# One core: the product with the base weights by eight float32 matmuls per tile instead of twenty-four float32r matmuls on high and low halves

## The chip, the cores and the metric

One core of one Trainium2 chip. The metric is the device time of one execution in microseconds, the median of several runs.

## What is computed

`x` is (128, 32, 512) float32: 128 samples of 32 channels. A small network on `cond_128` (two gelu layers, softmax over K = 8) gives each sample a 32 x 32 channel mixing matrix and a bias. The mixed rows go through a linear layer with 512 x 512 base weights and through a mixture of eight LoRA experts of rank 8, of which the two best by gate count; `x` is added.

```python
att = softmax(gelu(gelu(cond @ W0 + b0) @ W1 + b1) @ W2 + b2)
agg_w = einsum('bk,koi->boi', att, weight); agg_b = att @ bias_k
xf = (einsum('boi,bih->boh', agg_w, x) + agg_b[:, :, None]).reshape(-1, 512)
probs = softmax(xf @ gate_W.T); w, sel = top_k(probs, 2); w = w / sum(w)
h = einsum('td,erd->ter', xf, A) * (dense(w, sel)[:, :, None] * 2.0)
out = x + xf @ W_base.T + einsum('ter,eor->to', h, B)
```

## The kernel before

The 4096 rows are 32 tiles of 128 rows (four samples each). All tensors are float32; `P` is 128, `C` = 4 chunks of 128 along the contraction, `HALF` is 256, `GA` = 72 the 64 LoRA and 8 gate columns, `WIDE` = 584. Weights are prepared at the start: TensorE transposes a block of `w_base` (`turn_w`, L526), ScalarE copies it from PSUM rounded to float32r (`w_hi`, L278), and VectorE subtracts the copy from the PSUM value to get the low half (`w_lo`, L377). `gate_w` and `lora_a` go the same way into columns 512 to 583 (L322, L427). The same is done with `lora_b` (`bT_hi`, `bT_lo`).

Each engine runs its own program; semaphores are the only order between them. Per tile t:

- TensorE, `step` (L633): the product of the right half and the gate, 328 columns, into bank `OB` (`base`, L586), which ends with `ga_done`; the transpose of the previous tile's gated LoRA values (`turn_hs`, L607), for which it waits on `hs_ready`; two thirds of the product of the left half, 256 columns, into bank `OA`; the four LoRA matmuls of the previous tile (`lora`, L597), for which it waits on `hsT_ready`; the last third; then the channel mix of tile t+2 (`mix`, L578), which is float32. Ahead of the right product it waits for `half_ready` of tile t-2, ahead of the left one for `out_ready` of tile t-2.
- `base` computes y_hi w_hi + y_hi w_lo + y_lo w_hi in float32r: three terms of four chunks, for each of the two halves, 24 matmuls per tile.
- ScalarE, `step` (L348): transposed LoRA values of t-1 to SBUF (L334), the exp of the gate (L353), and `yhi(t + 2)`, the mixed rows from PSUM to float32r (L328).
- VectorE, `step` (L498): `choose(t)` (L441), eight small instructions in a chain, after `ga_done`; `finish(t-1)` (L477), the output's two halves from PSUM plus `xb`, after `lora_done`; `scale(t)` (L460), which ends in `hs_parts` (L475) and `hs_ready`; then `ylo(t + 2)` (L430), the low half of the mixed rows.
- GpSimd, `step` (L246): `xb` = x plus the bias's part of the output, two passes of 128x512.
- SP: stores tile t-1 after `out_ready`, loads x of tile t+4 after the mix and `xb` of tile t.

In the last two tiles there is no mix, and one third instead of two thirds of the left product goes ahead of LoRA. At the start the mixing matrices are spread from PSUM into `agg_bd` by ScalarE (L312) and VectorE (L421); TensorE's left product of tile 0 is followed by mix(2), which needs all of them. L540, L543, L548 and L549 are the float32 matmuls of the small network, L624 and L629 those that sum the weights' rows, all at the start.

Of the kernel before, what the change touches and what calls it, by code (L numbers as in the profile page):

```python
# [5 lines left out]
def adaln_moe_ffn_kernel(nc, x, cond, w0, b0, w1, b1, w2, b2, mix_w, mix_b, w_base, gate_w, lora_a, lora_b, out):  # L6
# [11 lines left out]
    f32, f32r = mybir.dt.float32, mybir.dt.float32r  # L18
    ALU = mybir.AluOpType
    ACT = mybir.ActivationFunctionType  # L20
    AX = mybir.AxisListType

    P = 128
    BATCH, CH, D = x.shape
# [3 lines left out]
    GA = ER + E  # L28
    SPT = P // CH
    TILES = BATCH // SPT  # L30
    C = D // P
# [4 lines left out]
    HALF = D // 2  # L36
    WIDE = D + GA
# [9 lines left out]
    with ctx:  # L47
        def sb(name, shape, dt=f32):
            return ctx.enter_context(nc.sbuf_tensor(name, shape, dt))

        def sem(name):
            return ctx.enter_context(nc.semaphore(name))
# [30 lines left out]
        w_nat = sb("w_nat", [P, C, D])  # L83
        wT_hi = sb("wT_hi", [P, C, WIDE], f32r)
        wT_lo = sb("wT_lo", [P, C, WIDE], f32r)
        ga_nat = sb("ga_nat", [GA, D])
# [9 lines left out]
        xb_part = sb("xb_part", [P, 2, D])  # L96
        y_hi = sb("y_hi", [P, 2, C, P], f32r)
        y_lo = sb("y_lo", [P, 2, C, P], f32r)
        ga = sb("ga", [P, GA + 6])
# [14 lines left out]
        ps = ctx.enter_context(nc.psum_tensor("ps", [P, 8, 512], f32))  # L114
# [4 lines left out]
        YT, HT, OA, OB = 0, 2, 4, 6  # L119
        WT = (2, 3, 6, 7)  # L120
# [15 lines left out]
        att_ready, attT_ps, attT_ready = sem("att_ready"), sem("attT_ps"), sem("attT_ready")  # L136
        wT_ps, w_hi_ready, w_lo_ready = sem("wT_ps"), sem("w_hi_ready"), sem("w_lo_ready")
        gaT_ps, ga_hi_ready, ga_lo_ready = sem("gaT_ps"), sem("ga_hi_ready"), sem("ga_lo_ready")
        b_copied, bT_ps, b_hi_ready, b_lo_ready = sem("b_copied"), sem("bT_ps"), sem("b_hi_ready"), sem("b_lo_ready")
# [9 lines left out]
        mixed = sem("mixed")  # L149
        yhi_ready, ylo_ready = sem("yhi_ready"), sem("ylo_ready")  # L150
        ga_done = sem("ga_done")
# [121 lines left out]
        def _(act):  # L273
# [3 lines left out]

            def w_hi(a):  # L278

                act.wait_ge(wT_ps, a + 1)  # L280
                nc.scalar.activation(wT_hi[:, :, a * P:(a + 1) * P],
                                     ps[:, WT[a], :].rearrange("p (c n) -> p c n", c=C), ACT.Copy).then_inc(w_hi_ready, 1)

# [9 lines left out]
                                 accum_out=att_sum[:]).then_inc(att_exp_ready, 1)  # L293
            w_hi(0)
            w_hi(1)

            def w_row_sums(a):
# [6 lines left out]
            w_row_sums(1)  # L304
            w_hi(2)
            act.wait_ge(bd_zeroed, 2)
# [7 lines left out]
            spread(FIRST)  # L314
            w_hi(3)

            act.wait_ge(aggb_ps, 1)
            for s in range(SPT):
                nc.scalar.copy(agg_b[s * CH:(s + 1) * CH, :], ps[0:CH, 3, 0:BATCH]
                               .rearrange("p (t s) -> p s t", s=SPT)[:, s]).then_inc(aggb_ready, 1)  # L320
            act.wait_ge(gaT_ps, 1)
            nc.scalar.activation(wT_hi[:, :, D:WIDE], ps[:, 2, 0:C * GA].rearrange("p (c n) -> p c n", c=C),  # L322
                                 ACT.Copy).then_inc(ga_hi_ready, 1)

            def yhi(t, k):

                act.wait_ge(mixed, t + 1)
                nc.scalar.activation(y_hi[:, k % 2], ps[:, YT + k % 2, :].rearrange("p (c n) -> p c n", c=C),  # L328
                                     ACT.Copy).then_inc(yhi_ready, 1)

# [4 lines left out]

            yhi(0, 0)
            w_row_sums(2)
            w_row_sums(3)
            spread(OTHERS)
            yhi(1, 1)  # L340
            act.wait_ge(bT_ps, 1)
# [6 lines left out]
            def step(t, k, first, last):  # L348
                if not first:
                    copy_hsT(t - 1, (k - 1) % SLOTS)  # L350

                act.wait_ge(gap_ready, t + 1)
                nc.scalar.activation(gap_exp[:, k % 2], gap[:, k % 2], ACT.Exp).then_inc(gap_exp_ready, 1)  # L353
                if not last:
                    yhi(t + 2, k)

# [11 lines left out]
        def _(dve):  # L368
# [6 lines left out]
            nc.vector.memset(agg_bd[:, half // 2:half], 0.0).then_inc(bd_zeroed, 1)  # L375

            def w_lo(a):  # L377
                dve.wait_ge(w_hi_ready, a + 1)
                cols = slice(a * P, (a + 1) * P)
                nc.vector.tensor_tensor(wT_lo[:, :, cols], ps[:, WT[a], :].rearrange("p (c n) -> p c n", c=C),  # L380
                                        wT_hi[:, :, cols].bitcast(f32), ALU.subtract).then_inc(w_lo_ready, 1)


# [28 lines left out]
            nc.vector.tensor_copy(attT[:], ps[:, 0, 0:BATCH]).then_inc(attT_ready, 1)  # L412
            w_lo(0)
            w_lo(1)
            dve.wait_ge(bd_zeroed, 2)
            dve.wait_ge(aggT_ps, 1)

            def spread(tiles):
                for o in (0, 1):
                    for dst, src in agg_pieces(o, tiles):  # L420
                        nc.vector.tensor_copy(dst, src).then_inc(agg_by_dve, 1)  # L421

            spread(FIRST)
            w_lo(2)
            w_lo(3)
            dve.wait_ge(ga_hi_ready, 1)
            nc.vector.tensor_tensor(wT_lo[:, :, D:WIDE], ps[:, 2, 0:C * GA].rearrange("p (c n) -> p c n", c=C),  # L427
                                    wT_hi[:, :, D:WIDE].bitcast(f32), ALU.subtract).then_inc(ga_lo_ready, 1)

            def ylo(t, k):  # L430

                dve.wait_ge(yhi_ready, t + 1)
                nc.vector.tensor_tensor(y_lo[:, k % 2], ps[:, YT + k % 2, :].rearrange("p (c n) -> p c n", c=C),  # L433
                                        y_hi[:, k % 2].bitcast(f32), ALU.subtract).then_inc(ylo_ready, 1)

# [52 lines left out]

            ylo(0, 0)
            spread(OTHERS)  # L490
            ylo(1, 1)
            dve.wait_ge(b_hi_ready, 1)
# [5 lines left out]
            def step(t, k, turn, first, last, peeled):  # L498
                choose(t, k)
                if last and k == SLOTS - 1:  # L500

                    scale(t, k)
                if not first:
                    back = 1 if k == 0 else 0
                    finish(t - 1, (k - 1) % SLOTS, turn - back, peeled)
                if not (last and k == SLOTS - 1):
                    scale(t, k)
                if not last:
                    ylo(t + 2, k)

# [14 lines left out]
        def _(pe):  # L525
            def turn_w(a):  # L526

                pe.wait_ge(w_in[a], 16)
                for c in range(C):
# [20 lines left out]
                             stop=True).then_inc(logits_ps, 1)  # L550
# [10 lines left out]
            for j in range(BLOCKS):  # L561
                last = nc.tensor.matmul(ps[:, 4 + j // 4, (j % 4) * P:(j % 4 + 1) * P],
                                        mix_parts[:, j * OPB:(j + 1) * OPB].rearrange("p o i -> p (o i)"), attT[:],
                                        start=True, stop=True)
            last.then_inc(aggT_ps, 1)
            turn_w(3)
            pe.wait_ge(ga_in, 32)
            pe.wait_ge(w_lo_ready, 1)
            for c in range(C):
                last = nc.tensor.transpose(ps[:, 2, c * GA:(c + 1) * GA], ga_nat[:, c * P:(c + 1) * P],  # L570
                                           ident[0:GA, 0:GA])
            last.then_inc(gaT_ps, 1)
            pe.wait_ge(mixb_ready, 1)
            pe.wait_ge(w_lo_ready, 2)
            nc.tensor.matmul(ps[0:CH, 3, 0:BATCH], mix_parts[:, CH], attT[:],
# [9 lines left out]

            def base(t, k, out, cols, terms=range(3)):  # L586

                for term in terms:
                    if term == 2:
                        pe.wait_ge(ylo_ready, t + 1)  # L590
                    y, w = (y_lo if term == 2 else y_hi), (wT_lo if term == 1 else wT_hi)
                    for c in range(C):
                        last = nc.tensor.matmul(out, y[:, k % 2, c], w[:, c, cols], start=(term == 0 and c == 0),  # L593
                                                stop=(term == 2 and c == C - 1))
                return last
# [37 lines left out]
            def step(t, k, turn, first, last, peeled):  # L633

                if first:
                    pe.wait_ge(w_lo_ready, C)
                    pe.wait_ge(ga_lo_ready, 1)
                pe.wait_ge(yhi_ready, t + 1)
                if peeled and not first:
                    pe.wait_ge(b_lo_ready, 1)  # L640
                if not peeled:
                    pe.wait_ge(half_ready, t - 1)
                base(t, k, ps[:, OB + k % 2, 0:HALF + GA], slice(HALF, WIDE)).then_inc(ga_done, 1)
                if first:
                    sums()
                    turn_b()
                    pe.wait_ge(agg_by_act, 4 * SPT)
                    pe.wait_ge(agg_by_dve, 4 * SPT)
                else:
                    turn_hs(t - 1, (k - 1) % SLOTS)  # L650
                if not peeled:
                    pe.wait_ge(out_ready, t - 1)
                out, cols = ps[:, OA + k % 2, 0:HALF], slice(0, HALF)


                split = 1 if last else 2
                base(t, k, out, cols, range(split))
                if not first:
                    lora(t - 1, (k - 1) % SLOTS)
                base(t, k, out, cols, range(split, 3))  # L660
                if not last:
                    mix(t + 2, (k + 2) % SLOTS, turn + (1 if k >= SLOTS - 2 else 0))
# [38 lines left out]
```

## Time and profile before

| | |
|---|---|
| median of 3 runs | 197.2 us (196.62 to 197.75) |
| span of the profiled execution | 195.6 us |
| around the span, against the median | 1.6 us |
| TensorE matmul, weight load | 175.9 us, 163.6 us busy |
| VectorE | 174.4 us busy |
| ScalarE, GpSimd | 51.4 us, 80.5 us busy |
| mean granted TensorE clock | 0.991 |

For the profiled execution the profile gives its span only, from the first to the last instruction; its own device time is among or near the runs shown. A busy share says how full an engine is and not what it waits for. Matmuls are pipelined: a record's duration is a latency, and several overlap, so their throughput is read from start to start. A grouped line of the timeline gives the first start, the length from there to the last end, and the count.

### The profile page before, as it was taken

What the parts mean: (1) busy time and instruction counts of PE and PEld (TensorE: products, weight loads), DVE (VectorE), ACT (ScalarE), POOL (GpSimd) and SP (SyncE); (2) the same over time, 40 slices, a digit from 0 to 9 for tenths busy, and PEclk for the clock granted to TensorE, in tenths of its full rate; (3) what the DMA queues carried; (4) which work ended last, traced back from release to release, by engine and by line L of the source; (5) the groups of instructions that cost most, each with busy time, mean ns of one, the idle gap of its engine ahead of it and who ended that gap; (6) DMA issues with size and microseconds to landing.
All of it is one profiled execution on the core that took longest, in us unless ns stands there. A gap on an engine that the chain in (4) does not pass through costs nothing.

```text
span 195.6 us, 4150 instructions
## 1 busy us (share of the span) xinstructions
PE 175.9 (90%) x1237; PEld 163.6 (84%) x1237; DVE 174.4 (89%) x582; ACT 51.4 (26%) x139; POOL 80.5 (41%) x82
## 2 busy tenths in 40 slices
PE   2799764999999999999999999999999999999992
PEld 1689654989999988998899988899889888898991
DVE  6677799999999999998999999999999999999873
ACT  3678920212222221122222122122221212212210
POOL 7111089444444433444353534444444344353000
PEclk9999997899999999999999999999999999999999
DMA  2882020322323313333233232231233333331113
GB/s 68 251 148 88 0 52 7 107 84 89 105 85 125 112 54 107 107 107 109 107 107 107 107 107 88 77 133 66 70 103 110 105 107 107 107 107 55 54 57 107
DMA packets 15001, 18.55 MB, mean 95 GB/s; under 512 B 5672, under 2 KB 6312, under 8 KB 14992
## 3 DMA queue, kind: packets, MB, share of 16 engines
q1 hardware_dynamic: 14896, 18.45, 29.6%
q8 instruction: 4, 0.07, 0.2%
q14 instruction: 5, 0.04, 0.1%
q0 software_dynamic: 96, 0.00, 0.0%
HBM read 10.05 MB, written 8.39 MB: 94 GB/s over the span
## 4 chain that ended last, share of the span: by engine, by line
DVE 58%; issue 19%; PE 13%; ACT 4%; DVEq 2%; SPq 1%; DMA 1%; ACTq 0%
DVE hs L468 18%; PE ps L593 6%; DVE o_sb L486 5%; DVE gap L456 4%; DVE hs_parts L473 4%; DVE y_lo L433 3%; ACT agg_bd L312 3%; DVE taken L455 3%; DVE gate_inv L467 3%; DVE hs_parts L475 3%; DVE gate L465 3%; DVE rest L457 3%; DVE ga L448 2%; DVE o_sb L483 2%; DVE top L454 2%
## 5 line engine op out<-in xcount | busy, mean ns | idle before, releaser
L248 POOL TENSOR_TENSOR xb_part<-w_sum,agg_b 128x512 f32<-128x512 f32 x32 | 33.4, 1044 | 68.8 <-DMA x_sb<-in_x_dram 59.3
L593 PE MATMUL ps<-wT_hi,y_hi 128*128 128x328 f32 (+1 forms) x256 | 50.9, 321 | 2.8 <-ACT agg_bd L312 1.4
L253 POOL TENSOR_TENSOR xb<-xb_part,x_sb 128x512 f32<-128x512 f32 x32 | 41.3, 1290 | 20.2 <-DVE o_sb L486 18.6
L593 PE MATMUL ps<-wT_lo,y_hi 128*128 128x328 f32 (+1 forms) x256 | 45.3, 299 | 0.0
L593 PE MATMUL ps<-wT_hi,y_lo 128*128 128x328 f32 (+1 forms) x256 | 45.1, 298 | 0.0
L593 PEld LDWEIGHTS ps<-wT_hi,y_hi 128*128 128x128 f32 x256 | 38.7, 199 | 5.6 <-issue 3.2
L593 PEld LDWEIGHTS ps<-wT_lo,y_hi 128*128 128x128 f32 x256 | 38.3, 190 | 0.0
L593 PEld LDWEIGHTS ps<-wT_hi,y_lo 128*128 128x128 f32 x256 | 38.1, 190 | 0.0
L468 DVE SCALAR_TENSOR_TENSOR hs<-ga,gate_inv,gate 128x64 f32<-128x64 f32 x32 | 35.2, 1099 | 1.1
L582 PE MATMUL ps<-agg_bd,x_sb 128*128 (+1 forms) x256 | 35.4, 284 | 0.4 <-ACT agg_bd L312 0.4
L582 PEld LDWEIGHTS ps<-agg_bd,x_sb 128*128 128x128 f32 x256 | 32.8, 200 | 0.6 <-ACT agg_bd L312 0.6
L328 ACT ACTIVATE y_hi<-ps 128x512 fp32r<-128x512 f32 x32 | 19.2, 599 | 34.8 <-PE ps L582 34.8
L334 ACT ACTIVATE hsT<-ps 128x128 fp32r<-128x128 f32 x32 | 8.9, 278 | 61.2 <-PE ps L609 61.2
L433 DVE TENSOR_TENSOR y_lo<-ps,y_hi 128x512 fp32r<-128x512 f32 x32 | 21.9, 684 | 2.0 <-ACT y_hi L328 1.9
L609 PE MATMUL ps<-ident,hs_parts 128*128 128x128 f32 x32 | 10.5, 327 | 8.6 <-DVE hs_parts L475 7.2
L609 PEld LDWEIGHTS ps<-ident,hs_parts 128*128 128x128 f32 x32 | 4.4, 138 | 16.0 <-DVE hs_parts L475 15.8
L603 PE MATMUL ps<-bT_hi,hsT 128*128 128x256 f32 x64 | 17.2, 290 | 0.4 <-ACT hsT L334 0.4
L604 PE MATMUL ps<-bT_lo,hsT 128*128 128x256 f32 x64 | 16.8, 284 | 0.0
L353 ACT ACTIVATE gap_exp<-gap 128x8 f32<-128x8 f32 x32 | 6.7, 209 | 38.2 <-DVE gap L456 38.2
L456 DVE TENSOR_SCALAR gap<-ga,top 128x8 f32<-128x8 f32 x32 | 14.7, 459 | 1.1
L458 DVE TENSOR_TENSOR chosen<-rest,ga 128x8 f32<-128x8 f32 x32 | 14.4, 450 | 1.1
L483 DVE TENSOR_TENSOR o_sb<-ps,xb 128x256 f32<-128x256 f32 x32 | 13.4, 419 | 1.1 <-PE ps L604 0.6
(94 smaller groups left out, 167.1 us busy)
## 6 DMA issues: line engine op xcount, KB each, us to landing
x_sb<-in_x_dram SPq DMA_DIRECT2D x32, 256.0 KB, 2.7
out_dram<-o_sb SPq DMA_DIRECT2D x31, 256.0 KB, 2.1
w_nat<-in_L_ffn_W_base_dram SPq DMA_DIRECT2D x4, 256.0 KB, 3.4
out_dram<-o_sb SPq DMA_DIRECT2D x2, 128.0 KB, 1.8
w_sb<-in_L_cond_W_dram SPq DMA_DIRECT2D x2, 64.0 KB, 2.1
mix_raw<-in_L_cond_weight_dram SPq DMA_DIRECT2D x4, 32.0 KB
ga_nat<-in_L_ffn_A_dram SPq DMA_DIRECT2D x1, 128.0 KB
b_nat<-in_L_ffn_B_dram SPq DMA_DIRECT2D x4, 32.0 KB, 3.4
```

The lines of the kernel that those rows point to most:

```text
L248: nc.gpsimd.tensor_tensor(xb_part[:, k % 2], w_sum[:], agg_b[:, bass.ds(t, 1)].to_broadcast([P, D]), ALU.mult).then_inc(xb_step, 1)
L253: nc.gpsimd.tensor_tensor(xb[:, k], xb_part[:, k % 2], x_sb[:, k], ALU.add).then_inc(xb_ready, 1)
L328: nc.scalar.activation(y_hi[:, k % 2], ps[:, YT + k % 2, :].rearrange("p (c n) -> p c n", c=C), ACT.Copy).then_inc(yhi_ready, 1)
L433: nc.vector.tensor_tensor(y_lo[:, k % 2], ps[:, YT + k % 2, :].rearrange("p (c n) -> p c n", c=C), y_hi[:, k % 2].bitcast(f32), ALU.subtra ...
L456: nc.vector.tensor_scalar(gap[:, gp], ga[:, ER:GA], top8[:, 0:1], None, ALU.subtract).then_inc(gap_ready, 1)
L468: nc.vector.scalar_tensor_tensor(out=hs[:].rearrange("p (e r) -> p e r", e=E), in0=ga[:, 0:ER].rearrange("p (e r) -> p e r", e=E), scalar= ...
L483: nc.vector.tensor_tensor(o_sb[:, k, HALF:D], ps[:, OB + k % 2, 0:HALF], xb[:, k, HALF:D], ALU.add).then_inc(half_ready, 1)
L582: last = nc.tensor.matmul(ps[:, YT + k % 2, c * P:(c + 1) * P], x_sb[:, k, c * P:(c + 1) * P], rhs, start=True, stop=True)
L593: last = nc.tensor.matmul(out, y[:, k % 2, c], w[:, c, cols], start=(term == 0 and c == 0), stop=(term == 2 and c == C - 1))
L603: nc.tensor.matmul(out, hsT[:, k % 2], bT_hi[:, cols], start=False, stop=False, skip_group_check=True)
L604: nc.tensor.matmul(out, hsT[:, k % 2], bT_lo[:, cols], start=False, stop=True, skip_group_check=True).then_inc(lora_done, 1)
L609: nc.tensor.transpose(ps[:, HT, 0:P], hs_parts[:, k % 2].rearrange("p h n -> p (h n)"), ident[:]).then_inc(hsT_ps, 1)
```

## The change

The transposed weights and the mixed rows are kept once, in float32, in `wT` and `y`. `base` issues one float32 matmul per chunk and half, 8 per tile. VectorE's subtractions `w_lo`, the one for gate and A, and `ylo` are dropped, with their semaphores; what waited for them waits for ScalarE's copies. In all but the last two tiles three of the four chunks of the left product now go ahead of LoRA and one behind; in the last two tiles one and three. LoRA's own float32r pair, the mix, and all else stay. The diff, cut (the renamed uses of `w_hi`, `yhi` and of their semaphores are left out, and the calls of the dropped functions):

```diff
-        wT_hi = sb("wT_hi", [P, C, WIDE], f32r)
-        wT_lo = sb("wT_lo", [P, C, WIDE], f32r)
+        wT = sb("wT", [P, C, WIDE])
...
-        y_hi = sb("y_hi", [P, 2, C, P], f32r)
-        y_lo = sb("y_lo", [P, 2, C, P], f32r)
+        y = sb("y", [P, 2, C, P])
...
-            def w_hi(a):
+            def copy_w(a):
 
                 act.wait_ge(wT_ps, a + 1)
-                nc.scalar.activation(wT_hi[:, :, a * P:(a + 1) * P],
-                                     ps[:, WT[a], :].rearrange("p (c n) -> p c n", c=C), ACT.Copy).then_inc(w_hi_ready, 1)
+                nc.scalar.activation(wT[:, :, a * P:(a + 1) * P],
+                                     ps[:, WT[a], :].rearrange("p (c n) -> p c n", c=C), ACT.Copy).then_inc(w_ready, 1)
...
-            def yhi(t, k):
+            def copy_y(t, k):
 
                 act.wait_ge(mixed, t + 1)
-                nc.scalar.activation(y_hi[:, k % 2], ps[:, YT + k % 2, :].rearrange("p (c n) -> p c n", c=C),
-                                     ACT.Copy).then_inc(yhi_ready, 1)
+                nc.scalar.activation(y[:, k % 2], ps[:, YT + k % 2, :].rearrange("p (c n) -> p c n", c=C),
+                                     ACT.Copy).then_inc(y_ready, 1)
...
-            def w_lo(a):
-                dve.wait_ge(w_hi_ready, a + 1)
-                cols = slice(a * P, (a + 1) * P)
-                nc.vector.tensor_tensor(wT_lo[:, :, cols], ps[:, WT[a], :].rearrange("p (c n) -> p c n", c=C),
-                                        wT_hi[:, :, cols].bitcast(f32), ALU.subtract).then_inc(w_lo_ready, 1)
...
-            dve.wait_ge(ga_hi_ready, 1)
-            nc.vector.tensor_tensor(wT_lo[:, :, D:WIDE], ps[:, 2, 0:C * GA].rearrange("p (c n) -> p c n", c=C),
-                                    wT_hi[:, :, D:WIDE].bitcast(f32), ALU.subtract).then_inc(ga_lo_ready, 1)
-
-            def ylo(t, k):
-
-                dve.wait_ge(yhi_ready, t + 1)
-                nc.vector.tensor_tensor(y_lo[:, k % 2], ps[:, YT + k % 2, :].rearrange("p (c n) -> p c n", c=C),
-                                        y_hi[:, k % 2].bitcast(f32), ALU.subtract).then_inc(ylo_ready, 1)
...
-            def base(t, k, out, cols, terms=range(3)):
-
-                for term in terms:
-                    if term == 2:
-                        pe.wait_ge(ylo_ready, t + 1)
-                    y, w = (y_lo if term == 2 else y_hi), (wT_lo if term == 1 else wT_hi)
-                    for c in range(C):
-                        last = nc.tensor.matmul(out, y[:, k % 2, c], w[:, c, cols], start=(term == 0 and c == 0),
-                                                stop=(term == 2 and c == C - 1))
+            def base(k, out, cols, chunks=range(C)):
+
+                for c in chunks:
+                    last = nc.tensor.matmul(out, y[:, k % 2, c], wT[:, c, cols], start=(c == 0), stop=(c == C - 1))
                 return last
...
-                split = 1 if last else 2
-                base(t, k, out, cols, range(split))
+                split = 1 if last else 3
+                base(k, out, cols, range(split))
                 if not first:
                     lora(t - 1, (k - 1) % SLOTS)
-                base(t, k, out, cols, range(split, 3))
+                base(k, out, cols, range(split, C))
```

## Rows read from the trace of the kernel before

**Rows 1.** The page: busy time, and the chain that ended last, by engine.

```profile
PE 175.9 (90%) x1237; PEld 163.6 (84%) x1237; DVE 174.4 (89%) x582; ACT 51.4 (26%) x139; POOL 80.5 (41%) x82
...
DVE 58%; issue 19%; PE 13%; ACT 4%; DVEq 2%; SPq 1%; DMA 1%; ACTq 0%
```

**Rows 2.** Windows: us, busy (count) of PE, PEld, DVE, ACT, POOL, clock, DMA, GB/s.

```profile
32.16:38.44 6.28, 6.28 (x38) 6.20 (x38) 6.00 (x18) 1.09 (x3) 4.43 (x4) 0.73 0.15 48
38.44:184.34 145.90, 141.09 (x1039) 131.68 (x1038) 136.99 (x477) 30.41 (x84) 63.08 (x54) 1.00 0.30 99
184.34:188.35 4.01, 4.01 (x32) 3.90 (x29) 2.94 (x16) 0.48 (x2) 0.00 (x0) 1.00 0.18 65
```

**Rows 3.** Waits over the whole span: total us, times, longest.

```profile
PEld ps L609 <- DVE hs_parts L475: 15.8, 28, 4.9
...
PEld ps L593 <- issue: 3.2, 11, 0.4
```

**Rows 4.** Timeline of TensorE, one steady tile: start us, length us, engine, line.

```profile
179.56 0.33 PE L609 MATMUL ps<-ident,hs_parts 128*128 128x128 f32 x1 [0.21 <-DVE hs_parts L475]
...
180.21 0.64 PE L593 MATMUL ps<-wT_lo,y_hi 128*128 128x256 f32 x4
180.69 0.28 PE L603 MATMUL ps<-bT_hi,hsT 128*128 128x256 f32 x1
...
181.16 0.65 PE L593 MATMUL ps<-wT_hi,y_lo 128*128 128x256 f32 x4
181.64 1.05 PE L582 MATMUL ps<-agg_bd,x_sb 128*128 128x128 f32 x8
182.45 0.85 PE L593 MATMUL ps<-wT_hi,y_hi 128*128 128x328 f32 x4
...
183.74 0.76 PE L593 MATMUL ps<-wT_hi,y_lo 128*128 128x328 f32 x4
184.34 0.27 PE L609 MATMUL ps<-ident,hs_parts 128*128 128x128 f32 x1
```

**Rows 5.** Groups by shape, whole span: count, busy us, mean ns, idle before.

```profile
L593 PE MATMUL ps<-wT_hi,y_lo 128*128 128x328 f32 x128 | 24.3, 311 | 0.0
...
L433 DVE TENSOR_TENSOR y_lo<-ps,y_hi 128x512 fp32r<-128x512 f32 x32 | 21.9, 684 | 2.0 <-ACT y_hi L328 1.9
L593 PE MATMUL ps<-wT_lo,y_hi 128*128 128x256 f32 x128 | 20.9, 286 | 0.0
```

**Rows 6.** Float32 matmuls by line: duration ns min/median/max (last row: timeline).

```profile
L540 PE MATMUL ps<-condT,w_sb x2: 421/502/582, 3.7 to 4.1; 128*128 128x128 f32 x2
...
L548 PE MATMUL ps<-w_sb,h2T x2: 361/372/382, 6.2 to 6.5; 128*128 128x8 f32 x2
...
L624 PE MATMUL ps<-ident,ga_col x2: 226/249/272, 20.1 to 20.2; 72*128 72x72 f32 x2
...
L629 PE MATMUL ps<-ident,w_col x8: 275/275/322, 20.3 to 21.1; 128*128 128x128 f32 x8
...
20.26 1.10 PE L629 MATMUL ps<-ident,w_col 128*128 128x128 f32 x8
```

**Rows 7.** Timeline of VectorE, one contended tile, and one start near the end.

```profile
106.05 0.21 DVE L448 SCALAR_TENSOR_TENSOR ga<-ga_sum,agg_b,ps 128x8 f32<-128x8 f32 x1
...
107.41 0.42 DVE L483 TENSOR_TENSOR o_sb<-ps,xb 128x256 f32<-128x256 f32 x1
...
110.28 0.23 DVE L475 TENSOR_TENSOR hs_parts<-hs,hs_parts 128x64 f32<-128x64 f32 x1
...
184.54 0.22 DVE L448 SCALAR_TENSOR_TENSOR ga<-ga_sum,agg_b,ps 128x8 f32<-128x8 f32 x1 [0.48 <-PE ps L593]
```

**Rows 8.** Timeline of TensorE: two starts of the start-up, one at the end.

```profile
23.17 0.74 PE L593 MATMUL ps<-wT_hi,y_hi 128*128 128x256 f32 x4 [1.37 <-ACT agg_bd L312]
...
32.16 0.42 PE L609 MATMUL ps<-ident,hs_parts 128*128 128x128 f32 x1 [4.60 <-DVE hs_parts L475]
...
191.24 0.33 PE L609 MATMUL ps<-ident,hs_parts 128*128 128x128 f32 x1 [0.57 <-DVE hs_parts L475]
```

More of the change, by code:

```diff
@@ L136, in adaln_moe_ffn_kernel @@
         att_ready, attT_ps, attT_ready = sem("att_ready"), sem("attT_ps"), sem("attT_ready")
-        wT_ps, w_hi_ready, w_lo_ready = sem("wT_ps"), sem("w_hi_ready"), sem("w_lo_ready")
-        gaT_ps, ga_hi_ready, ga_lo_ready = sem("gaT_ps"), sem("ga_hi_ready"), sem("ga_lo_ready")
+        wT_ps, w_ready = sem("wT_ps"), sem("w_ready")
+        gaT_ps, ga_ready = sem("gaT_ps"), sem("ga_ready")
         b_copied, bT_ps, b_hi_ready, b_lo_ready = sem("b_copied"), sem("bT_ps"), sem("b_hi_ready"), sem("b_lo_ready")
@@ L149, in adaln_moe_ffn_kernel @@
         mixed = sem("mixed")
-        yhi_ready, ylo_ready = sem("yhi_ready"), sem("ylo_ready")
+        y_ready = sem("y_ready")
         ga_done = sem("ga_done")
@@ L293, in _ @@
                                  accum_out=att_sum[:]).then_inc(att_exp_ready, 1)
-            w_hi(0)
-            w_hi(1)
+            copy_w(0)
+            copy_w(1)
             def w_row_sums(a):
@@ L304, in _ @@
             w_row_sums(1)
-            w_hi(2)
+            copy_w(2)
             act.wait_ge(bd_zeroed, 2)
@@ L314, in _ @@
             spread(FIRST)
-            w_hi(3)
+            copy_w(3)
             act.wait_ge(aggb_ps, 1)
@@ L321, in _ @@
             act.wait_ge(gaT_ps, 1)
-            nc.scalar.activation(wT_hi[:, :, D:WIDE], ps[:, 2, 0:C * GA].rearrange("p (c n) -> p c n", c=C),
-                                 ACT.Copy).then_inc(ga_hi_ready, 1)
-            def yhi(t, k):
+            nc.scalar.activation(wT[:, :, D:WIDE], ps[:, 2, 0:C * GA].rearrange("p (c n) -> p c n", c=C),
+                                 ACT.Copy).then_inc(ga_ready, 1)
+            def copy_y(t, k):
                 act.wait_ge(mixed, t + 1)
-                nc.scalar.activation(y_hi[:, k % 2], ps[:, YT + k % 2, :].rearrange("p (c n) -> p c n", c=C),
-                                     ACT.Copy).then_inc(yhi_ready, 1)
+                nc.scalar.activation(y[:, k % 2], ps[:, YT + k % 2, :].rearrange("p (c n) -> p c n", c=C),
+                                     ACT.Copy).then_inc(y_ready, 1)
             def copy_hsT(t, k):
@@ L334, in copy_hsT @@
                 nc.scalar.activation(hsT[:, k % 2], ps[:, HT, 0:P], ACT.Copy, scale=2.0).then_inc(hsT_ready, 1)
-            yhi(0, 0)
+            copy_y(0, 0)
             w_row_sums(2)
@@ L339, in _ @@
             spread(OTHERS)
-            yhi(1, 1)
+            copy_y(1, 1)
             act.wait_ge(bT_ps, 1)
@@ L354, in step @@
                 if not last:
-                    yhi(t + 2, k)
+                    copy_y(t + 2, k)
             for k in range(SLOTS):
@@ L412, in _ @@
             nc.vector.tensor_copy(attT[:], ps[:, 0, 0:BATCH]).then_inc(attT_ready, 1)
-            w_lo(0)
-            w_lo(1)
             dve.wait_ge(bd_zeroed, 2)
@@ L423, in _ @@
             spread(FIRST)
-            w_lo(2)
-            w_lo(3)
-            dve.wait_ge(ga_hi_ready, 1)
-            nc.vector.tensor_tensor(wT_lo[:, :, D:WIDE], ps[:, 2, 0:C * GA].rearrange("p (c n) -> p c n", c=C),
-                                    wT_hi[:, :, D:WIDE].bitcast(f32), ALU.subtract).then_inc(ga_lo_ready, 1)
-            def ylo(t, k):
-                dve.wait_ge(yhi_ready, t + 1)
-                nc.vector.tensor_tensor(y_lo[:, k % 2], ps[:, YT + k % 2, :].rearrange("p (c n) -> p c n", c=C),
-                                        y_hi[:, k % 2].bitcast(f32), ALU.subtract).then_inc(ylo_ready, 1)
             def link(ins, t, n):
@@ L487, in finish @@
                                         ALU.add).then_inc(out_ready, 1)
-            ylo(0, 0)
             spread(OTHERS)
-            ylo(1, 1)
             dve.wait_ge(b_hi_ready, 1)
@@ L507, in step @@
                     scale(t, k)
-                if not last:
-                    ylo(t + 2, k)
             for k in range(SLOTS):
@@ L567, in _ @@
             pe.wait_ge(ga_in, 32)
-            pe.wait_ge(w_lo_ready, 1)
+            pe.wait_ge(w_ready, 1)
             for c in range(C):
@@ L573, in _ @@
             pe.wait_ge(mixb_ready, 1)
-            pe.wait_ge(w_lo_ready, 2)
+            pe.wait_ge(w_ready, 2)
             nc.tensor.matmul(ps[0:CH, 3, 0:BATCH], mix_parts[:, CH], attT[:],
@@ L635, in step @@
                 if first:
-                    pe.wait_ge(w_lo_ready, C)
-                    pe.wait_ge(ga_lo_ready, 1)
-                pe.wait_ge(yhi_ready, t + 1)
+                    pe.wait_ge(w_ready, C)
+                    pe.wait_ge(ga_ready, 1)
+                pe.wait_ge(y_ready, t + 1)
                 if peeled and not first:
@@ L642, in step @@
                     pe.wait_ge(half_ready, t - 1)
-                base(t, k, ps[:, OB + k % 2, 0:HALF + GA], slice(HALF, WIDE)).then_inc(ga_done, 1)
+                base(k, ps[:, OB + k % 2, 0:HALF + GA], slice(HALF, WIDE)).then_inc(ga_done, 1)
                 if first:
```

## The prediction

> **What bounds the kernel now.** I read the page's engine shares first. TensorE's matmuls and VectorE are both busy for nine tenths of the span, and the chain that ended last runs mostly over VectorE [rows 1]. So VectorE sets the pace and TensorE is close behind. How close is what decides here, since the change takes work from VectorE and alters it on TensorE.
>
> The windows view gives the pace. From the transpose of the gated LoRA values of tile 1 (38.44 us) to that of tile 29 (184.34 us), 28 tiles take 145.90 us, 5.21 us each, at the full granted clock [rows 2]. The waits say who stops whom: TensorE's weight side waits 28 times for `hs_parts` (15.8 us, of which 4.9 us is one start-up wait), and 11 times for nothing that the trace shows (3.2 us) [rows 3].
>
> The timeline of one tile gives TensorE's floor. Start to start in [rows 4]: transpose and high-high product of the left columns 0.65, low-high 0.48, LoRA 0.47, high-low 0.48, mix of tile t+2 0.81, then of the right columns and the gate high-high and low-high 1.29 and high-low 0.60. That is 4.78 us from transpose to transpose, with no wait between. TensorE therefore idles about 0.43 us per tile on average: this is all that TensorE can take on before it sets the pace itself.
>
> The price of one record is read from a grouped line as (its length minus one duration) / (count minus 1): a float32r matmul of 328 columns takes (0.76 - 0.311)/3 = 0.150 us, one of 256 columns (0.64 - 0.286)/3 = 0.118 us [rows 4, 5]. The durations of about 0.3 us are latencies, and overlap.
>
> **The change part by part.**
> Removed from TensorE, per tile: 12 records of 328 columns and 12 of 256: 12 x 0.150 + 12 x 0.118 = 3.22 us.
>
> Added: 4 float32 matmuls of 328 columns and 4 of 256. How many records is that? The mix product is float32: 4 matmuls a tile, and x8 records [rows 4]. So 16 records. What one of them costs at these widths the trace does not show; it shows float32 only up to 128 columns. Three readings:
> - The first record of an isolated float32 matmul is the longer one: 582 ns at 128 columns (L540) and 382 ns at 8 columns (L548), at the lower clock [rows 6]. 200 ns for 120 columns is 1.67 ns a column: two cycles at 1.2 GHz.
> - Second records say less: 421 ns against 361, and at the upper clock 275 ns for 128 columns (L629) against 226 and 272 ns for the two of 72 columns (L624) [rows 6]. Between 0.05 and 0.9 ns a column, this fits two cycles at 2.4 GHz (0.833) and also one.
> - The spacing of 128-column float32 records is (1.05 - 0.275)/7 = 0.111 us in the mix [rows 4] and (1.10 - 0.275)/7 = 0.118 us in L629 [rows 6], at least the 0.107 us of 256 cycles. Alone this proves nothing, as the weight load could set it.
>
> The isolated first records are the only rows that vary the width alone, and nothing sets the second apart in the code. So I take two cycles a column for each record, plus 4 to 11 ns (0.111 and 0.118 less 0.107), in the middle 8 ns: 0.281 us at 328 columns, 0.221 us at 256. Added: 8 x 0.281 + 8 x 0.221 = 4.02 us. Lower bound: no extra, 8 x (0.273 + 0.213) = 3.89 us. Upper bound: the float32r rows at twice the price, 8 x (0.300 + 0.236) = 4.29 us. The middle is nearest to the float32 rows.
>
> The Trainium skill, "FP8 and Floating Point Precision", section "TensorE Precision Notes", says that true FP32 takes four passes through the array. With nothing added per record that would be the lower bound's sum, and the result 205.8 us; both float32 spacings in the trace lie above that ideal.
>
> TensorE's floor goes from 4.78 to 4.78 - 3.22 + 4.02 = 5.58 us, which is above the present pace of 5.21. So TensorE becomes the bound. The 3.2 us of stops that the trace doesn't explain [rows 3] may lie in VectorE's shadow today; I count them in full, as 0.10 a tile over some 30 tiles: pace 5.68, and 28 x (5.68 - 5.21) = **+13.2 us**.
>
> Removed from VectorE: one `y_lo` per tile, 684 ns [rows 5]. It lies on the chain now, but once TensorE sets the pace it returns nothing. Is VectorE then in time? From the end of the right-column product it starts 0.20 us later (184.34 to 184.54) and a contended pass from `ga` to `hs_parts` takes 110.51 - 106.05 = 4.46 us [rows 7], together 4.66. New is that `finish` may stand for LoRA, which now comes after six float32 records instead of eight float32r ones: 0.18 for the transpose with what the first product adds today (0.65 less 4 x 0.118) + 6 x 0.221 + 2 x 0.118 + about 0.28 of drain (L629's record) = 2.0 us after that end, where choosing is done at 0.20 + 1.36 = 1.56 [rows 7]. The 0.45 us are added: 5.11, against 5.58 when TensorE wants `hs_parts`. Slack 0.47 us, so no wait, thinly. The other thing that TensorE asks of VectorE is the drained right half (`half_ready`): 2.0 + 0.42 = 2.4 us after that end, wanted at 5.58 - 8 x 0.281 = 3.3, so it is in time too.
>
> ScalarE's copies keep shape and number, and nothing waits for a subtraction after them. A y copy has more than a step until it is used: nothing. No DMA is added or moved. SP's queue issues x and output at the same places, but its steps follow the tile pace, so they only spread. GpSimd's two passes per tile keep their length.
>
> Start-up. VectorE loses four `wT_lo`, one for gate and A, and two `y_lo`. They lie beside ScalarE's `agg_bd` copies, which release TensorE at 23.17 after 1.37 us of idle [rows 8]. The first product is up to 1 us longer and fits in that idle. Choosing tile 0 waits for `ga_sum`, so at most 0.1 us is won; I take 0. TensorE still idles some 4 us before the first transpose (4.60 us now [rows 8]) and restarts at the lower clock. From 32.16 to 38.44 the granted mean was 0.73 [rows 2]: 3.4 us at 1.2 GHz, 1.7 us lost. New: 5.58 + 1.7 = 7.3 instead of 6.28: **+1.0 us**. If the clock holds it is -0.7.
>
> End. The step from 184.34 to 188.35 is all TensorE (4.01 of 4.01 busy [rows 2]): 4.02 - 3.22 = **+0.8 us**. The last stretch hangs on VectorE (transpose at 191.24 after a wait of 0.57 [rows 8]); TensorE's 2.3 us still fit in its 2.9: 0.
>
> Sum +15.0 us. The profiled span is 195.6 us; the median of the runs is 197.2, so 1.6 us lie around the span and stay. Span 210.6, **time about 212**.
>
> **The rivals.**
> 1. *One cycle a column in each record* (faster). Then a pair costs 2 x 0.150 and 2 x 0.118, base 2.14 us, TensorE's floor 3.70. VectorE then sets the pace with 5.21 - 0.65 = 4.56: 28 x 0.65 = 18.2 us less, some 179 us. For: records of 128 columns could be bound by weight loads, so their spacing doesn't exclude it. Against: the two first records, 582 and 382 ns [rows 6]. If only the second record ran at one cycle, the base would be 4 x (0.281 + 0.150 + 0.221 + 0.118) = 3.08 us and both engines near 4.65, some 182 us. It decides from a price of pair under 0.46 us (328 and 256 columns together), where my range begins at 0.49. The Trainium skill, "Perfetto Trace Analysis", section "Engine Utilization", gives half the output rate for FP32_LOW_HIGH; read as the rate of the whole matmul this is this rival, read per record it is my forecast. Chance 0.05.
> 2. *Break-even*: a record costs 0.786 ns a column (0.459 for 328 and 256 together), just at the present pace. Time 197. It needs a price under two cycles a column and under each float32 spacing seen. It would also come out if half the waits that I count vanished with a gain at start-up. Chance 0.03.
> 3. *TensorE bound and waits on top*: GpSimd's passes stretch VectorE's small operations so that `hs_parts` is 0.2 us late in each tile, 28 x 0.2 = +5.6: 217.6. The slack of 0.47 is against it. Chance 0.10.
>
> The forecast itself has 0.82.
>
> **How the numbers follow.** Slower by over 0.5% holds forecast and rival 3: 0.92; within 0.5% (about what a measurement can tell from no change) 0.03; faster 0.05. Range: low end from the lower bound, pace 5.46 with no stop: 28 x 0.25 + 1.0 + 0.7 = +8.6, 205.8, and 1.7 less if the clock holds at start-up, 204.1; high end from the upper bound, pace 5.85 + 0.10: 20.7 + 1.3 + 1.1 = +23.1, 220.3. I give 204.5 to 220.
>
> **What would show it.** Two records per base matmul, 0.28 and 0.22 us apart, at full clock; a pace near 5.68; TensorE busy for nearly all the steady stretch; waits for `hs_parts` gone from it; VectorE waiting for the right-column product once per tile, some 0.5 to 0.9 us; chain over TensorE. It is wrong if records are 0.15 apart (rival 1), or if `hs_parts` is still waited for in each tile (rival 3).

## The result, and the profile after

The changed kernel took 204.2 us (median of 4 runs, 203.6 to 206.1) against 197.5 us of the kernel before (4 runs): ratio 1.038, interval 1.032 to 1.044. The ratio leaves out the one execution of the kernel before that took 199.6 us, a slow one. It is slower, as forecast, by 7 us instead of 15; the median lies just under the low end of the range, 204.5. The span of the profiled execution went from 195.6 to 202.7 us.

The page of the changed kernel, busy time and the chain that ended last by engine; they answer to [rows 1]:

```profile
PE 189.3 (93%) x981; PEld 155.0 (76%) x981; DVE 154.1 (76%) x545; ACT 51.2 (25%) x139; POOL 79.8 (39%) x82
...
PE 84%; DVE 6%; ACT 5%; SPq 1%; DMA 1%; issue 1%; DVEq 0%; ACTq 0%
```

The chain has moved from VectorE (58%) to TensorE (84%). The windows, cut at the same transposes as [rows 2] (tile 0 to 1, tile 1 to 29, tile 29 to 30, the rest):

```profile
32.34:39.39 7.05, 7.05 (x30) 5.73 (x30) 5.63 (x16) 1.08 (x3) 4.40 (x4) 0.77 0.23 76
39.39:190.78 151.39, 151.39 (x814) 124.88 (x813) 121.07 (x448) 30.34 (x84) 62.40 (x54) 1.00 0.28 94
190.78:195.50 4.72, 4.72 (x23) 3.50 (x22) 2.93 (x16) 0.49 (x2) 0.00 (x0) 1.00 0.14 56
195.50:202.70 7.20, 3.74 (x19) 2.50 (x17) 3.75 (x18) 0.76 (x3) 0.00 (x0) 1.00 0.20 73
```

The stretch of the kernel before that answers to the last line, from its transpose of tile 30 on:

```profile
188.35:195.60 7.25, 3.39 (x24) 2.69 (x21) 3.75 (x18) 0.76 (x3) 0.00 (x0) 1.00 0.21 75
```

These lines hold the whole difference: start +0.18 (32.16 to 32.34), first step 7.05 - 6.28 = +0.77, steady tiles 151.39 - 145.90 = +5.49, last full step 4.72 - 4.01 = +0.71, end 7.20 - 7.25 = -0.05; together +7.1. In the steady tiles TensorE is busy for 151.39 of 151.39 us, and the pace is 5.407 us against 5.211. The timeline of TensorE in one tile, answering to [rows 4]:

```profile
104.27 0.27 PE L578 MATMUL ps<-ident,hs_parts 128*128 128x128 f32 x1
104.38 1.46 PE L563 MATMUL ps<-wT,y 128*128 128x256 f32 x6
105.49 0.47 PE L572 MATMUL ps<-bT_hi,hsT 128*128 128x256 f32 x1
...
106.14 0.59 PE L563 MATMUL ps<-wT,y 128*128 128x256 f32 x2
106.58 1.05 PE L556 MATMUL ps<-agg_bd,x_sb 128*128 x8
107.47 2.37 PE L563 MATMUL ps<-wT,y 128*128 128x328 f32 x8
109.68 0.27 PE L578 MATMUL ps<-ident,hs_parts 128*128 128x128 f32 x1
```

and its groups in the steady window, with the mean durations:

```profile
L563 PE MATMUL ps<-wT,y 128*128 128x328 f32 x225 | 66.9, 439 | 0.0
L563 PE MATMUL ps<-wT,y 128*128 128x256 f32 x224 | 57.5, 379 | 0.0
```

One record of 328 columns costs (2.37 - 0.439)/7 = 0.276 us, one of 256 columns (1.46 - 0.379)/5 = 0.216 us: two cycles a column at 2.4 GHz (0.273, 0.213) and 3 ns. The waits of the changed kernel, over the span:

```profile
DVE ga L426 <- PE ps L563: 23.7, 30, 1.9
...
PEld ps L578 <- DVE hs_parts L453: 6.1, 7, 4.4
```

VectorE now waits for the right-column product in 30 tiles, 0.8 us each. The wait for `hs_parts` of 28 times [rows 3] is down to 7, most of it the one of the start.

### The profile page after: what moved, and what is told of

The parts are those of the page before. It is cut to its first block, busy times and chain, and to the rows that moved or that the text cites. A ratio compares the mean times of both kernels' runs of the same rounds, so it can differ in the third digit from the quotient of the medians.

```text
span 202.7 us, 3591 instructions
## 1 busy us (share of the span) xinstructions
PE 189.3 (93%) x981; PEld 155.0 (76%) x981; DVE 154.1 (76%) x545; ACT 51.2 (25%) x139; POOL 79.8 (39%) x82
## 4 chain that ended last, share of the span: by engine, by line
PE 84%; DVE 6%; ACT 5%; SPq 1%; DMA 1%; issue 1%; DVEq 0%; ACTq 0%
PE ps L563 59%; PE ps L556 14%; PE ps L572 4%; PE ps L573 4%; ACT agg_bd L310 3%; PE ps L578 2%; DMA mix_raw<-in_L_cond_weight_dram 1%; PE ps L536 1%; DVE hs_parts L453 1%; DVE gap L434 1%; DVE hs L446 1%; ACT w_copy L298 1%; ACT y L326 1%; DVE hs_parts L451 1%; PE ps L504 1%
## 5 line engine op out<-in xcount | busy, mean ns | idle before, releaser
L563 PE MATMUL ps<-wT,y 128*128 128x256 f32 (+1 forms) x512 | 141.3, 413 | 1.0 <-ACT agg_bd L310 1.0
L563 PEld LDWEIGHTS ps<-wT,y 128*128 128x128 f32 x512 | 91.3, 193 | 24.9 <-ACT agg_bd L310 1.3
L326 ACT ACTIVATE y<-ps 128x512 f32<-128x512 f32 x32 | 19.1, 597 | 47.6 <-PE ps L556 47.6
L426 DVE SCALAR_TENSOR_TENSOR ga<-ga_sum,agg_b,ps 128x8 f32<-128x8 f32 x32 | 7.1, 222 | 23.7 <-PE ps L563 23.7
L572 PE MATMUL ps<-bT_hi,hsT 128*128 128x256 f32 x64 | 22.6, 375 | 0.4 <-ACT hsT L332 0.4
L461 DVE TENSOR_TENSOR o_sb<-ps,xb 128x256 f32<-128x256 f32 x32 | 13.4, 419 | 2.4 <-PE ps L573 2.1
L572 PEld LDWEIGHTS ps<-bT_hi,hsT 128*128 128x128 f32 x64 | 12.4, 193 | 2.0 <-ACT hsT L332 1.2
L434 DVE TENSOR_SCALAR gap<-ga,top 128x8 f32<-128x8 f32 x32 | 12.3, 386 | 1.1
L464 DVE TENSOR_TENSOR o_sb<-ps,xb 128x256 f32<-128x256 f32 x32 | 13.2, 412 | 0.0
L573 PEld LDWEIGHTS ps<-bT_lo,hsT 128*128 128x128 f32 x64 | 12.3, 192 | 0.8
L429 DVE SCALAR_TENSOR_TENSOR ga<-ga_sum,agg_b,ps 128x64 f32<-128x64 f32 x32 | 9.0, 281 | 1.1
```

The lines of the kernel that those rows point to most:

```text
L326: nc.scalar.activation(y[:, k % 2], ps[:, YT + k % 2, :].rearrange("p (c n) -> p c n", c=C), ACT.Copy).then_inc(y_ready, 1)
L434: nc.vector.tensor_scalar(gap[:, gp], ga[:, ER:GA], top8[:, 0:1], None, ALU.subtract).then_inc(gap_ready, 1)
L461: nc.vector.tensor_tensor(o_sb[:, k, HALF:D], ps[:, OB + k % 2, 0:HALF], xb[:, k, HALF:D], ALU.add).then_inc(half_ready, 1)
L563: last = nc.tensor.matmul(out, y[:, k % 2, c], wT[:, c, cols], start=(c == 0), stop=(c == C - 1))
L572: nc.tensor.matmul(out, hsT[:, k % 2], bT_hi[:, cols], start=False, stop=False, skip_group_check=True)
L573: nc.tensor.matmul(out, hsT[:, k % 2], bT_lo[:, cols], start=False, stop=True, skip_group_check=True).then_inc(lora_done, 1)
```

## The experiments

The question was no longer whether TensorE is the bound, but why the loss is half of what was forecast, and what each half of the change is worth. Ratios are to runs of the kernel before on the same chip. The pace is that of the 28 tiles from transpose 1 to transpose 29.

**VectorE's part alone.**

```diff
-                    if term == 2:
-                        pe.wait_ge(ylo_ready, t + 1)
-                    y, w = (y_lo if term == 2 else y_hi), (wT_lo if term == 1 else wT_hi)
+                    y, w = y_hi, (wT_lo if term == 1 else wT_hi)
...
-                if not last:
-                    ylo(t + 2, k)
```

> The kernel before without y_lo on VectorE; the third term takes y_hi again instead of y_lo, so all 24 float32r matmuls per tile stay (the term y_lo x w_hi is left out of the result). Only VectorE's part of the change. Theory (VectorE set the pace of 5.21 us, TensorE's floor was 4.78): VectorE's pass falls by 0.65 to 4.56, TensorE takes over at 4.8 to 4.9, 28 tiles x 0.35 = some 10 us less, 187 us, and TensorE is busy throughout. Rival (TensorE or a loop of waits over both set the pace before): nothing is won, 196 to 198 us.

Measured: 190.8 us, ratio 0.960 (0.952 to 0.967), pace 4.99. VectorE did set the pace, and its relief by itself is worth 8 us. The expected pace of 4.8 to 4.9 and time of 187 us were missed: TensorE still waits for `hs_parts` 23 times in this run (11.6 us, of which 3.8 are one start-up wait).

**TensorE's part alone.**

```diff
+                dve.wait_ge(y_ready, t + 1)
+                nc.vector.tensor_tensor(y_lo[:, k % 2], ps[:, YT + k % 2, :].rearrange("p (c n) -> p c n", c=C),
+                                        y[:, k % 2], ALU.subtract).then_inc(ylo_ready, 1)
...
                 if not last:
+                    pe.wait_ge(ylo_ready, t + 1)
                     mix(t + 2, (k + 2) % SLOTS, turn + (1 if k >= SLOTS - 2 else 0))
```

> The changed kernel with VectorE's subtraction of 684 ns per tile put back (its result is used by nobody; TensorE waits for it only ahead of the mix that overwrites its input). Only TensorE's part of the change. Theory (TensorE sets the pace at 5.41 us and VectorE idles 0.7 to 1.1 us per tile): the subtraction fits into the idle time, 204 to 206 us, VectorE's wait for the right-column product falls to 0.1 to 0.4 us. Rival (VectorE still matters, since it is only just in time for the transpose): 0.2 to 0.3 us per tile, 210 to 213 us.

Measured: 204.6 us, ratio 1.029 (1.019 to 1.038), pace 5.414, against 204.2 us and 5.407 without the load. TensorE's weight side waits for `hs_parts` 13 times instead of 7, 1.2 us more in total, and the pace grows by 0.007 us. The subtraction costs next to nothing beside float32 matmuls: the 8 us that VectorE's relief is worth alone are worth nothing in the change.

**The price of float32 taken away.**

```diff
-        wT = sb("wT", [P, C, WIDE])
+        wT = sb("wT", [P, C, WIDE], f32r)
...
-        y = sb("y", [P, 2, C, P])
+        y = sb("y", [P, 2, C, P], f32r)
```

> The changed kernel with y and the weights rounded to float32r, so each of the eight matmuls per tile is one record instead of two (the low halves are left out of the result). Nothing differs but the price of the base product. Theory: TensorE's need falls to some 2.6 us per tile, VectorE's pass alone is left: 4.55 to 4.7 us per tile, 28 x 0.75 = 21 less, 180 to 184 us. Records 0.150 and 0.118 us apart if float32r itself has that price, 0.139 and 0.109 if the order of the three terms made it. Rival (some wait other than the price of float32 holds the pace): above 195 us.

Measured: 182.2 us, ratio 0.921 (0.912 to 0.929), pace 4.69. The order of waits that the change brings holds nothing up; only the records' price does. VectorE is at its own pace here: TensorE's weight side waits for `hs_parts` in all 32 tiles, 48.9 us. TensorE stops in each tile and the granted clock of the steady stretch is 0.91, so the records' price is read only where the clock is at its full level, and from the second record of a group on: 0.15 us apart at 328 columns, 0.117 at 256. That is the price of the kernel before, now with one term, so float32r itself has it, not the order of the three terms.

**64 more columns in the left product.**

```diff
-                out, cols = ps[:, OA + k % 2, 0:HALF], slice(0, HALF)
+                out, cols = ps[:, OA + k % 2, 0:HALF + 64], slice(0, HALF + 64)
```

> The changed kernel with the left product over 320 columns instead of 256; the 64 extra columns land in an unused part of the PSUM bank. Eight more-by-64-column records per tile. Theory (two cycles a column in both records of a float32 matmul, TensorE bound): 8 x 64 x 0.833 ns = 0.427 us per tile, 32 tiles, 13.6 us more, 217 to 218.5 us; records 0.269 us apart. Rival a (one cycle in the second record): 10.2 us more, 214.5. Rival b (a fixed price per record up to some width): 204 to 206 us.

Measured: 216.3 us, ratio 1.094 (1.084 to 1.105), pace 5.834. 5.834 - 5.407 = 0.427 us per tile for 8 x 64 columns: 0.833 ns a column, two cycles at 2.4 GHz in both records. Rival a would have given 0.32. The total is 0.7 us under the 217 expected. In the profiled execution (215.9 us) the clock did not fall at the start (mean 1.000), but two others with a mean of 0.989 took 216.2 and 216.5 us, so that is not the whole reason.

**LoRA one chunk earlier.**

```diff
-                split = 1 if last else 3
+                split = 1 if last else 2
```

> The changed kernel with two chunks of the left product ahead of LoRA instead of three. Theory (TensorE's work per tile is a plain sum with no wait in it): LoRA comes 0.43 us earlier, its values are there by then or 0 to 0.2 us late; nothing changes beyond 0.5%, 203.5 to 206 us. Rival (the order matters, LoRA waits for ScalarE's copy of the transposed values): some 0.2 us per tile, 210 us.

Measured: 206.1 us, ratio 1.040 (1.032 to 1.048), pace 5.414. The pace is the changed kernel's to 0.01 us; in the steady tiles the order doesn't matter. The median is 0.1 us over the expected limit. The profile puts that on the first step, by these windows (the same stretch as above, and the steady tiles):

```profile
32.26:40.60 8.34, 8.34 (x29) 6.89 (x30) 5.52 (x16) 1.08 (x3) 5.43 (x5) 0.64 0.19 64
40.60:192.19 151.59, 151.59 (x813) 124.92 (x812) 121.24 (x448) 30.31 (x84) 61.48 (x53) 1.00 0.28 94
```

The granted mean in the first step is 0.64 where the changed kernel had 0.77, and the step is 1.3 us longer. TensorE had idled 3.87 us before it in both.

**GpSimd's first pass moved to ScalarE, in the kernel before.**

```diff
-                nc.gpsimd.tensor_tensor(xb_part[:, k % 2], w_sum[:],
-                                        agg_b[:, bass.ds(t, 1)].to_broadcast([P, D]), ALU.mult).then_inc(xb_step, 1)
...
+                nc.scalar.activation(xb_part[:, k], w_sum[:], ACT.Copy,
+                                     scale=agg_b[:, bass.ds(t, 1)]).then_inc(xb_step, 1)
```

> The kernel before with GpSimd's first pass per tile (w_sum times the tile's bias, 1044 ns) moved to ScalarE, three tiles ahead; GpSimd keeps its second pass of 1290 ns. All of the arithmetic stays. Theory (GpSimd's passes stretch VectorE's small operations: 467 ns instead of 170 for one of them, 459 instead of 230 for another): VectorE's pass falls from 5.21 by 0.3 to 0.5 us, TensorE's floor of 4.78 is next, pace 4.8 to 4.95, 187 to 192 us. Rival (the stretch comes from the second pass alone): 196 to 199 us.

Measured: 183.4 us (181.0 to 184.1), ratio 0.923 (0.912 to 0.933), pace 4.712. Better than expected, and the best kernel here with all of the arithmetic. The profiled execution is the longest of the four (184.1 us, granted mean 0.61 in the first step); its steady tiles ran at the full clock, and TensorE has no idle time in them:

```profile
39.08:171.01 131.93, 131.93 (x1038) 131.23 (x1036) 121.80 (x476) 47.26 (x111) 34.70 (x27) 1.00 0.33 108
```

and the small VectorE operations are shorter. Two groups of this run, and below them the same two of the kernel before:

```profile
L464 DVE TENSOR_SCALAR gap<-ga,top 128x8 f32<-128x8 f32 x32 | 8.4, 263 | 1.1
L466 DVE TENSOR_TENSOR chosen<-rest,ga 128x8 f32<-128x8 f32 x32 | 6.2, 195 | 1.1
```

```profile
L456 DVE TENSOR_SCALAR gap<-ga,top 128x8 f32<-128x8 f32 x32 | 14.7, 459 | 1.1
L458 DVE TENSOR_TENSOR chosen<-rest,ga 128x8 f32<-128x8 f32 x32 | 14.4, 450 | 1.1
```

So GpSimd's first pass cost VectorE some 0.45 us per tile in these two alone, though neither waits for a result of it. The rival falls. The averages mix two cases, as the timeline of the kernel before shows: GpSimd's first pass in two tiles, and VectorE operations that start while it runs.

```profile
45.04 1.04 POOL L248 TENSOR_TENSOR xb_part<-w_sum,agg_b 128x512 f32<-128x512 f32 x1 [1.90 <-DMA x_sb<-in_x_dram]
45.08 1.03 DVE L456 TENSOR_SCALAR gap<-ga,top 128x8 f32<-128x8 f32 x1
...
107.44 1.04 POOL L248 TENSOR_TENSOR xb_part<-w_sum,agg_b 128x512 f32<-128x512 f32 x1 [2.49 <-DMA x_sb<-in_x_dram]
107.75 0.41 DVE L486 TENSOR_TENSOR o_sb<-ps,xb 128x256 f32<-128x256 f32 x1
108.08 0.43 DVE L465 SCALAR_TENSOR_TENSOR gate<-gap_exp,chosen 128x8 f32<-128x8 f32 x1
```

`gap` ends at 46.11 and `gate` at 108.51, each 0.03 us after the pass (46.08 and 108.48); with GpSimd idle they take 0.23 and 0.15 us. `o_sb`, which has one of its inputs in PSUM, takes its usual 0.41 us inside the pass. The whole trace goes this way: all 31 of `taken`, `gap`, `chosen` and `gate` that start inside a pass of GpSimd, about one per tile, are held until 0.02 to 0.03 us after its end, and none of the 27 `o_sb`. `hs` (L468 before), which runs beside the second pass, is held in 29 of 32 tiles in both kernels: 1.06 us on average in this run, 1.10 before. Near the end of the kernel before, when GpSimd is idle, one execution of it takes 0.28 us; the timeline of VectorE there:

```profile
186.97 0.28 DVE L468 SCALAR_TENSOR_TENSOR hs<-ga,gate_inv,gate 128x64 f32<-128x64 f32 x1
```

The Trainium skill, "SBUF — State Buffer", section "Who interferes with whom", says that VectorE and GpSimd share a pair of ports as an exclusive lock, that a VectorE instruction with two inputs in SBUF contends with a GpSimd instruction that reads SBUF, and that copies and `tensor_scalar` can enter a mode that uses both ports. By these rows the trace agrees: `chosen`, `gate` and `hs` have two such inputs, `gap` is a `tensor_scalar` and `taken` a copy.

**The same, without `y_lo` too.** The edit is the first and the sixth together.

> The kernel before with the pass on ScalarE and without y_lo on VectorE (the third term takes y_hi again, so y_lo x w_hi is left out of the result; all 24 matmuls stay). Theory (with the pass on ScalarE TensorE is the bound at 4.70 us per tile, start to start 0.150 and 0.118 us): taking another 0.65 us from VectorE wins nothing more in the steady tiles and up to 1 us at the start, 181 to 184 us. Rival (VectorE and TensorE are level, so each still costs): 176 to 180 us.

Measured: 183.4 us, ratio 0.926 (0.919 to 0.934), pace 4.712, that of the run before. Less work on VectorE wins nothing more; hence 4.71 us is TensorE's floor with 24 float32r matmuls.

**The changed kernel with GpSimd's pass on ScalarE.** The edit is the sixth, applied to the changed kernel.

> The changed kernel with the same move of GpSimd's first pass to ScalarE that brought the kernel before to 183.4 us. All of the arithmetic stays. Theory (TensorE alone sets the changed kernel's pace, 5.41 us): nothing is won, 203 to 206 us, and the distance between the base product in float32 and in float32r, both now TensorE bound, is 5.41 - 4.70 = 0.71 us per tile, 20 to 22 us in all. Rival (GpSimd's passes cost the changed kernel something through VectorE): 198 to 201 us.

Measured: 202.4 us, ratio 1.023 (1.014 to 1.032), pace 5.407. The tiles win nothing, as TensorE is alone on the path. The median is 0.6 us under the expected 203 and 1.8 us under the changed kernel. In the profiled execution, 202.5 us, the first step is shorter:

```profile
31.85:37.32 5.47, 5.47 (x30) 4.53 (x31) 3.67 (x16) 1.70 (x4) 1.27 (x1) 1.00 0.32 97
```

5.47 us at the full clock instead of 7.05; the other 0.5 us of the 2.0 between the two profiled spans come from an earlier first transpose (31.85 us instead of 32.34). TensorE had idled 3.05 us before the step, not 3.87. That the shorter idle time kept the clock up is likely, but no run varied it alone.

**Half of the chunks in each form.** Chunks 2 and 3 of the kernel before as one float32 matmul, chunks 0 and 1 as three float32r terms, `y_lo` half as wide.

```diff
-                    y, w = (y_lo if term == 2 else y_hi), (wT_lo if term == 1 else wT_hi)
-                    for c in range(C):
+                    lhs, w = ((y, wT), (y_hi, wT_hi), (y_hi, wT_lo), (y_lo, wT_hi))[term]
+                    for c in range(2):
```

> The kernel before with chunks 2 and 3 of the base product in float32 (one matmul) and chunks 0 and 1 as the three float32r terms; y_lo and its subtraction are half as wide. All of the arithmetic stays. Theory (sum per engine): TensorE 4.78 - 1.61 + 4 x (0.276 + 0.216) = 5.14 us, VectorE 5.21 - 0.3 = 4.9, pace 5.15 to 5.25, 195 to 199 us, no difference that can be measured, with TensorE as the bound. Rival (changes between float32 and float32r cost extra): 0.3 us per tile, 206 us.

Measured: 196.7 us, ratio 0.993 (0.989 to 0.997), pace 5.132, a gain of 0.7%. The sum of TensorE's work nearly holds when the two forms are mixed: (4.712 + 5.407)/2 = 5.06, and 0.07 is left. TensorE's idle time is 0.01 of it (0.39 us in the 28 tiles); the rest may lie where one form follows the other, which no run separates. The rival's 0.3 us per tile falls.

## Why the prediction was right in direction and twice too large

- *The bound moves from VectorE to TensorE.* Right, and shown: the chain, the idle times, and the run with the subtraction put back.
- *A float32 matmul is two records of two cycles a column.* Right: 0.276 and 0.216 us a record, and 0.833 ns for each added column. Rival 1 falls with it, and so does its reading of FP32_LOW_HIGH as the rate of the whole matmul; rival 2 falls too, as 328 and 256 columns together cost 0.492 us and not 0.459. The four passes of the Trainium skill, "FP8 and Floating Point Precision", section "TensorE Precision Notes", agree with these rows.
- *The size.* Pace 5.68 forecast, 5.407 measured, 28 x 0.273 = 7.6 us: nearly the whole miss. It has three sources. First, the step "I count them in full": the 3.2 us of unexplained stops became 0.10 us a tile and proved to be zero; the steady stretch has no idle time at all. They lay in VectorE's shadow, so 2.8 us of the forecast were counted for nothing. Second, the extra of 8 ns a record: it is 3 ns, so the base costs 3.94 us instead of 4.02, 2.2 us in 28 tiles. Third, TensorE's floor "with no wait between": 4.78 read from one tile, 4.71 by the two runs in which TensorE alone sets the pace, 1.9 us. The tile chosen began at a transpose that had just waited, and the start of the next group lagged with it: 0.65 us to the second group, 0.58 in the tile at 39.08 us of the run with GpSimd's pass on ScalarE, whose transpose did not wait. Some 0.02 us per tile is not assigned.
- *The low end of the range* was no bound. It stood on a pace of 5.46 and on a clock that holds at start-up (204.1 us). The clock fell (0.77), and the pace of 5.407 came out under 5.46 although the records cost more than in that sum: the floor of 4.78 was too high. That the measured time lies so near the low end owes nothing to the reasoning of that end.
- *The upper bound by float32r at twice the price* was no bound from the nearest thing. Float32r runs 0.150 us for 328 columns, 10% over one cycle a column; float32 runs 1% over two. The run with one float32r term shows the same surplus, so it isn't the order of the three terms; what else makes it is open.
- *VectorE is in time.* Right, with more room than the 0.47 us counted: it waits 0.8 us per tile. Rival 3 falls.
- *Start-up and end.* +1.0 and +0.8 forecast, +0.95 (0.77, and 0.18 by which the first transpose comes later) and +0.71 measured; end stretch unchanged, as said.
- *What the loss hides.* The change costs TensorE 5.407 - 4.712 = 0.695 us per tile, of which only 0.196 show against the kernel before, because VectorE had made TensorE wait. With GpSimd's pass on ScalarE in both, nearly the whole of it shows: 202.4 against 183.4 us, 19 us where 20 to 22 were expected; in the profiled executions the first step took 5.47 us at a granted mean of 1.00 in the one and 7.31 at 0.61 in the other, which hides 1.8 us of it.

## What to carry to other kernels

At 256 to 328 columns, price a float32 matmul at four cycles per column of the moving operand (n x 4 / 2.4 GHz, plus 3 ns for each of its two records) and the three-term float32r split at three and a third. At these widths the split is the cheaper one on TensorE, and it pays with a subtraction on another engine. When the engine next to the bound has unexplained stops, ask whether they are only the bound's shadow before adding them to its time as the new bound; here they vanished. And read its floor from several tiles, and from one whose first instruction did not wait. Before trading work between two engines, look for the third that slows one of them: here moving one pass off GpSimd was worth 15 us, more than any form of the product that keeps its arithmetic.

## What the hardware showed that was not expected

How much one pass on GpSimd weighs: 1.04 us of it per tile lengthened two VectorE operations on 8 columns from 0.26 and 0.20 to 0.46 and 0.45 us on average, and the kernel by 15 us. It does so all or nothing: an operation of 0.23 us that starts just after the pass has begun lasts 1.03 us, until the pass is over.

The first step of the steady part varies with the granted clock by up to 2.9 us between otherwise equal kernels: 5.47 us at 1.00 after 3.05 us of idle TensorE, 7.05 at 0.77 and 8.34 at 0.64, both after 3.87. In the eleven profiled executions the clock held where TensorE had idled 3.05 and 3.44 us before the first transpose and fell in the nine where it had idled 3.49 to 5.08. How long it then stayed at 1.2 GHz does not follow the idle time: the mean was 0.73 after 4.60 us and 0.61 after 3.79. The time goes with the clock also in the changed kernel's own four runs: 203.6 us with a mean clock of 0.999 and 0.997, 204.9 with 0.992, 206.1 with 0.983. A difference of 1% between two kernels of this shape can be that alone, so paces, not totals, were compared.
